# Re-ordering the four instruction lists of a gated cross-attention kernel and taking out five filler matmuls

**Profiler page.** How to read it: one execution, slowest core, us unless ns; L and a number is a source line. 1 busy time by engine, 2 the same in 40 slices (tenths; PEclk the granted TensorE clock), 3 DMA queues, 4 the chain that set the end, 5 groups by cost and what they waited for, 6 DMA issues and landing times.

```text
span 208.0 us, 4505 instructions
## 1 busy us (share of the span) xinstructions
PE 202.8 (98%) x1505; PEld 169.6 (82%) x1505; DVE 148.1 (71%) x529; ACT 130.4 (63%) x414; POOL 71.7 (34%) x74
## 2 busy tenths in 40 slices
PE   7999999999999999999999999999999999999993
PEld 3577868888689899787978988888886799988993
DVE  1789997679967698778698889997479673235310
ACT  3387657849676787674765838979996820168300
...
GB/s 194 325 364 178 3 203 0 5 202 0 3 0 2 0 5 2 3 2 3 0 2 3 0 2 3 0 28 178 2 0 3 0 0 34 48 25 0 21 36 58
DMA packets 9297, 10.06 MB, mean 48 GB/s; under 512 B 1330, under 2 KB 8116, under 8 KB 9268
## 3 DMA queue, kind: packets, MB, share of 16 engines
...
...
## 4 chain that ended last, share of the span: by engine, by line
PE 93%; DVE 3%; ACT 1%; issue 1%
PE bank L513 56%; PE bank L1342 8%; PE bank L1314 8%; PE bank L1456 8%; PE bank L1297 3%; PE bank L1352 3%; PE bank L1514 2%; PE bank L1382 2%; ACT expd L764 1%; PE bank L1235 1%; PE bank L1419 1%; PE bank L1222 1%; DVE wkv_lo L1073 1%; PE bank L1274 1%; DVE x_sb L1175 0%
## 5 line engine op out<-in xcount | busy, mean ns | idle before, releaser
L630 POOL TENSOR_TENSOR probs<-expd,row_rcp 128x512 f32<-128x512 f32 x39 | 40.3, 1052 | 54.3 <-DVE row_rcp L1008 49.8
L764 ACT ACTIVATE expd<-expd,neg_max 128x128 f32<-128x128 f32 x128 | 49.6, 392 | 2.4 <-DVE neg_max L998 2.4
L998 DVE CUSTOM_DVE_ANT_0 expd<-bank,mask_bias 128x128 f32<-128x128 f32 x128 | 28.2, 285 | 2.1 <-PE bank L1314 2.1
L513 PE MATMUL bank<-xhT_pair,wq_pair 128*128 128x256 f32 x192 | 26.1, 289 | 0.0
L513 PE MATMUL bank<-wo_pair,oT_pair 128*128 128x256 f32 x192 | 26.0, 287 | 0.0
L513 PEld LDWEIGHTS bank<-xhT_pair,wq_pair 128*128 128x128 f32 x192 | 23.8, 191 | 2.0 <-issue 1.2
L764 ACT ACTIVATION_READ_ACCUMULATOR expd<-expd,neg_max 128x1 f32 x128 | 24.4, 191 | 0.0
L513 PEld LDWEIGHTS bank<-wo_pair,oT_pair 128*128 128x128 f32 x192 | 23.9, 190 | 0.5 <-issue 0.4
L513 PE MATMUL bank<-wq_pair,gelu_pair 128*128 128x256 f32 x192 | 23.6, 283 | 0.1
L513 PEld LDWEIGHTS bank<-wq_pair,gelu_pair 128*128 128x128 f32 x192 | 23.3, 192 | 0.5 <-DVE x_sb L1175 0.4
L1342 PE MATMUL bank<-ident,probs 128*128 128x128 f32 x160 | 21.1, 275 | 0.0
...
## 6 DMA issues: line engine op xcount, KB each, us to landing
...
```

The lines of the kernel that those rows point to most:

```text
L513: last = nc.tensor.matmul(bank_ap, lhs(a), rhs(c), start=start and n == 0, stop=stop and n == 2)
L630: nc.gpsimd.tensor_tensor(probs[:, r, :].rearrange("p (h k) -> p h k", h=hb), expd[:, r, :].rearrange("p (h k) -> p h k", h=hb), row_rcp[: ...
L764: last = nc.scalar.activation(here, here, ACT.Exp, bias=neg_max[:, r, h:h + 1], scale=-1.0, accum_out=row_sum[:, r, h:h + 1])
L998: last = nc.vector.tensor_tensor_reduce(expd[:, r, h * w:(h + 1) * w], SC[n % 2][:, h * w:(h + 1) * w], mask_bias[:, first:first + w], -1. ...
```

**Starting point.**

| | before |
|---|---|
| time, median of 3 | 209.85 us |
| span of the profiled execution | 208.0 us |
| TensorE matmul busy | 202.8 us (98%), 1505 matmuls |
| TensorE weight loads busy | 169.6 us (82%) |
| VectorE busy | 148.1 us (71%) |
| ScalarE busy | 130.4 us (63%) |
| GpSimd busy | 71.7 us (34%) |
| chain that ended last | TensorE 93%, VectorE 3%, ScalarE 1%, issue 1% |
| granted TensorE clock | 1.00, and 0.98 from 180 us on |

**Reference program.**

```python
# x (4,256,256), ctx (4,512,128), mask (4,512), True where memory is valid only past the sequence's length
mem = einsum('bme,de->bmd', ctx, W_mem)                       # layer 0
attn = softmax(einsum('bnd,bmd->bnm', x, mem) / sqrt(256))
c = einsum('bnm,bmd->bnd', attn, mem)
x = x + sigmoid(concat([x, c]) @ W_gate + b_gate) * c
x = x * rsqrt(mean(x*x) + 1e-6) * norm_w
qn = layernorm(x, g, b)                                       # layer 1, 16 heads of 64
q, (k, v) = qn @ Wq / 8, split(ctx @ Wkv)
o = softmax(where(mask, q @ k.T, -big)) @ v
x = x + tanh(attn_gate) * (o @ Wo)
x = x + tanh(ff_gate) * (gelu(layernorm(x, g2, b2) @ W1) @ W2)
```

**Change tried.** The fillers go, with the constant and the view that fed them. All four lists behind `("branch", ...)` are in another order; the set of the other stages is the same. (An entry such as `("wo", 0, 0)` for VectorE or `("splitk",)` for GpSimd is one for which that engine issues nothing.) The rest of the lists differs in the same manner as what is shown.

```diff
-DUMMIES = (3, 2)
 TENSOR_ORDER = (
-    ("branch", "PE"), ("dummy", 0), ("v", "hot", 0, 0), ("dummy", 1), ("v", "hot", 0, 1), ("ctxT", 1),
-    ("spread", "ctx", 0, 0), ("weights",), ("u", 0), ("gatemem",), ("k", "hot", 0), ("ctxT", 2), ("xT", 1),
-    ("k", "hot", 1), ("gate", 0), ("k", "hot", 2), ("y", 1), ("v", "hot", 1, 0), ("k", "hot", 3), ("k", "hot", 4),
+    ("branch", "PE"), ("v", "hot", 0, 0), ("ctxT", 1), ("ctxT", 2), ("v", "hot", 0, 1), ("spread", "ctx", 0, 0),
+    ("weights",), ("u", 0), ("gatemem",), ("k", "hot", 0), ("k", "hot", 1), ("k", "hot", 2), ("xT", 1), ("gate", 0),
+    ("v", "hot", 1, 0), ("v", "hot", 1, 1), ("y", 1), ("v", "hot", 2, 0), ("scores", "ctx", 1, 0), ("k", "hot", 3),
...
-    ("spread", "head", 1, 3), ("q", 2, 1), ("spread", "ctx", 3, 0), ("wo", 1, 0), ("scores", "head", 2, 1),
-    ("u", 3), ("av", 1, 2), ("scores", "head", 2, 2), ("gate", 3), ("av", 1, 3), ("spread", "head", 2, 0),
+    ("scores", "head", 2, 0), ("av", 1, 1), ("spread", "head", 1, 3), ("wo", 1, 0), ("spread", "ctx", 3, 0),
+    ("scores", "head", 2, 1), ("av", 1, 2), ("u", 3), ("v", "hot", 3, 1), ("spread", "head", 2, 0), ("gate", 3),
+    ("wo", 1, 1), ("scores", "head", 2, 2), ("av", 1, 3), ("spread", "head", 2, 1), ("q", 2, 3), ("wo", 1, 2),
...
-    ("spread", "head", 3, 3), ("wo", 3, 0), ("ff1", 0, 4), ("ff1", 0, 3), ("av", 3, 2), ("ff1", 0, 5),
-    ("ff1", 0, 6), ("av", 3, 3), ("ff1", 0, 7), ("wo", 3, 1), ("wo", 3, 2), ("h2T", 1, 0), ("wo", 3, 3),
-    ("ff2", 0, 0), ("ff2", 0, 1), ("ff2", 0, 2), ("h2T", 1, 1), ("ff2", 0, 3), ("ff1", 1, 0), ("ff1", 1, 1),
+    ("spread", "head", 3, 3), ("ff1", 0, 6), ("ff1", 0, 7), ("av", 3, 2), ("h2T", 1, 0), ("wo", 3, 1), ("wo", 3, 2),
+    ("av", 3, 3), ("ff2", 0, 0), ("wo", 3, 3), ("ff2", 0, 1), ("ff2", 0, 2), ("h2T", 1, 1), ("ff2", 0, 3),
...
 SCALAR_ORDER = (
-    ("wmem",), ("xT", 0), ("xpair",), ("y", 0), ("branch", "ACT"), ("exp", "ctx", 0, 0), ("hotpair",),
-    ("v", "hot", 0, 0), ("splitk",), ("spread", "ctx", 0, 0), ("weights",), ("u", 0), ("gatemem",), ("splitq", 0),
+    ("wmem",), ("xT", 0), ("xpair",), ("y", 0), ("branch", "ACT"), ("splitv",), ("hotpair",), ("exp", "ctx", 0, 0),
+    ("v", "hot", 0, 0), ("spread", "ctx", 0, 0), ("weights",), ("splitk",), ("splitq", 0), ("u", 0), ("gatemem",),
...
 VECTOR_ORDER = (
-    ("scores", "ctx", 0, 0), ("norm", "ctx", 0, 0), ("v", "hot", 0, 0), ("v", "hot", 0, 1), ("ctxT", 1),
-    ("spread", "ctx", 0, 0), ("hotpair",), ("weights",), ("splitk",), ("u", 0), ("lnq",), ("gatemem",), ("ctxT", 2),
+    ("scores", "ctx", 0, 0), ("hotpair",), ("norm", "ctx", 0, 0), ("v", "hot", 0, 0), ("ctxT", 1), ("ctxT", 2),
+    ("v", "hot", 0, 1), ("spread", "ctx", 0, 0), ("v", "hot", 1, 0), ("weights",), ("splitk",), ("u", 0), ("lnq",),
...
 POOL_ORDER = (
-    ("branch", "POOL"), ("norm", "ctx", 0, 0), ("splitv",), ("rms", 0), ("norm", "ctx", 1, 0), ("splito", 0),
-    ("splito", 1), ("xhat", 0), ("norm", "head", 0, 0), ("norm", "head", 0, 1), ("rms", 1), ("norm", "head", 0, 2),
+    ("branch", "POOL"), ("norm", "ctx", 0, 0), ("splitv",), ("rms", 0), ("splitk",), ("norm", "ctx", 1, 0),
+    ("splito", 0), ("splito", 1), ("norm", "head", 0, 0), ("xhat", 0), ("norm", "head", 0, 1), ("rms", 1),
...
-        busy = ident[:, :].bitcast(BF16)
...
-                    elif kind == "dummy":
-
-                        for _ in range(DUMMIES[st[1]]):
-                            nc.tensor.matmul(SPREAD[1][:, 0:N], busy[:, 0:P], busy[:, :], start=True, stop=True)
```

More of the change, by code:

```diff
@@ new lines @@
+    ("branch", "PE"), ("v", "hot", 0, 0), ("ctxT", 1), ("ctxT", 2), ("v", "hot", 0, 1), ("spread", "ctx", 0, 0),
+    ("weights",), ("u", 0), ("gatemem",), ("k", "hot", 0), ("k", "hot", 1), ("k", "hot", 2), ("xT", 1), ("gate", 0),
+    ("v", "hot", 1, 0), ("v", "hot", 1, 1), ("y", 1), ("v", "hot", 2, 0), ("scores", "ctx", 1, 0), ("k", "hot", 3),
+    ("k", "hot", 4), ("k", "hot", 5), ("xhT", 0), ("k", "hot", 6), ("k", "hot", 7), ("xT", 2),
+    ("spread", "ctx", 1, 0), ("q", 0, 0), ("u", 1), ("scores", "head", 0, 0), ("q", 0, 1), ("q", 0, 2),
@@ new lines @@
+    ("scores", "head", 0, 1), ("gate", 1), ("scores", "head", 0, 2), ("spread", "head", 0, 0), ("q", 0, 3),
+    ("v", "hot", 2, 1), ("av", 0, 0), ("scores", "head", 0, 3), ("y", 2), ("v", "hot", 3, 0),
+    ("spread", "head", 0, 1), ("scores", "ctx", 2, 0), ("xhT", 1), ("ctxT", 3), ("wo", 0, 0),
+    ("spread", "head", 0, 2), ("q", 1, 0), ("q", 1, 1), ("av", 0, 1), ("scores", "head", 1, 0), ("xT", 3),
+    ("spread", "head", 0, 3), ("q", 1, 2), ("spread", "ctx", 2, 0), ("av", 0, 2), ("scores", "head", 1, 1),
@@ new lines @@
+    ("q", 1, 3), ("u", 2), ("scores", "head", 1, 2), ("av", 0, 3), ("gate", 2), ("y", 3), ("wo", 0, 1), ("wo", 0, 2),
+    ("spread", "head", 1, 0), ("scores", "head", 1, 3), ("av", 1, 0), ("xhT", 2), ("scores", "ctx", 3, 0),
+    ("wo", 0, 3), ("spread", "head", 1, 1), ("q", 2, 0), ("q", 2, 2), ("q", 2, 1), ("spread", "head", 1, 2),
+    ("scores", "head", 2, 0), ("av", 1, 1), ("spread", "head", 1, 3), ("wo", 1, 0), ("spread", "ctx", 3, 0),
+    ("scores", "head", 2, 1), ("av", 1, 2), ("u", 3), ("v", "hot", 3, 1), ("spread", "head", 2, 0), ("gate", 3),
@@ new lines @@
+    ("wo", 1, 1), ("scores", "head", 2, 2), ("av", 1, 3), ("spread", "head", 2, 1), ("q", 2, 3), ("wo", 1, 2),
+    ("xhT", 3), ("av", 2, 0), ("scores", "head", 2, 3), ("wo", 1, 3), ("q", 3, 0), ("q", 3, 1), ("h2T", 0, 0),
+    ("scores", "head", 3, 0), ("av", 2, 1), ("spread", "head", 2, 2), ("q", 3, 2), ("spread", "head", 2, 3),
+    ("av", 2, 2), ("scores", "head", 3, 1), ("wo", 2, 0), ("wo", 2, 1), ("spread", "head", 3, 0),
[7 rows of a table added]
+)
+SCALAR_ORDER = (
+    ("wmem",), ("xT", 0), ("xpair",), ("y", 0), ("branch", "ACT"), ("splitv",), ("hotpair",), ("exp", "ctx", 0, 0),
+    ("v", "hot", 0, 0), ("spread", "ctx", 0, 0), ("weights",), ("splitk",), ("splitq", 0), ("u", 0), ("gatemem",),
+    ("v", "hot", 0, 1), ("splitq", 1), ("k", "hot", 0), ("xT", 1), ("k", "hot", 1), ("k", "hot", 2), ("gate", 0),
+    ("v", "hot", 1, 0), ("fuse", 0), ("y", 1), ("mask",), ("v", "hot", 1, 1), ("v", "hot", 2, 0),
+    ("exp", "ctx", 1, 0), ("k", "hot", 3), ("v", "hot", 2, 1), ("k", "hot", 4), ("k", "hot", 5), ("xhT", 0),
+    ("k", "hot", 6), ("xT", 2), ("spread", "ctx", 1, 0), ("splito", 0), ("rms", 0), ("rms", 1), ("u", 1),
+    ("splito", 1), ("exp", "head", 0, 0), ("gate", 1), ("exp", "head", 0, 1), ("spread", "head", 0, 0), ("fuse", 1),
+    ("exp", "head", 0, 2), ("av", 0, 0), ("y", 2), ("v", "hot", 3, 0), ("spread", "head", 0, 1), ("xhT", 1),
+    ("exp", "head", 0, 3), ("exp", "ctx", 2, 0), ("k", "hot", 7), ("av", 0, 1), ("spread", "head", 0, 2),
+    ("spread", "head", 0, 3), ("xT", 3), ("exp", "head", 1, 0), ("spread", "ctx", 2, 0), ("av", 0, 2),
+    ("exp", "head", 1, 1), ("u", 2), ("gate", 2), ("fuse", 2), ("av", 0, 3), ("y", 3), ("spread", "head", 1, 0),
+    ("exp", "head", 1, 2), ("xhT", 2), ("av", 1, 0), ("exp", "head", 1, 3), ("exp", "ctx", 3, 0),
+    ("spread", "head", 1, 1), ("spread", "head", 1, 2), ("av", 1, 1), ("spread", "head", 1, 3), ("exp", "head", 2, 0),
+    ("spread", "ctx", 3, 0), ("u", 3), ("av", 1, 2), ("exp", "head", 2, 1), ("rms", 2), ("spread", "head", 2, 0),
+    ("gate", 3), ("fuse", 3), ("av", 1, 3), ("exp", "head", 2, 2), ("av", 2, 0), ("xhT", 3), ("exp", "head", 2, 3),
+    ("spread", "head", 2, 1), ("split1", 0), ("av", 2, 1), ("spread", "head", 2, 2), ("h2T", 0, 0),
+    ("exp", "head", 3, 0), ("spread", "head", 2, 3), ("split1", 1), ("av", 2, 2), ("exp", "head", 3, 1), ("av", 2, 3),
+    ("h2T", 0, 1), ("spread", "head", 3, 0), ("exp", "head", 3, 2), ("av", 3, 0), ("spread", "head", 3, 1),
[5 rows of a table added]
+)
@@ new lines @@
+VECTOR_ORDER = (
+    ("wmem",), ("any",), ("xT", 0), ("ctxT", 0), ("xpair",), ("flag",), ("branch", "DVE"), ("ctxT", "hot"),
+    ("scores", "ctx", 0, 0), ("hotpair",), ("norm", "ctx", 0, 0), ("v", "hot", 0, 0), ("ctxT", 1), ("ctxT", 2),
+    ("v", "hot", 0, 1), ("spread", "ctx", 0, 0), ("v", "hot", 1, 0), ("weights",), ("splitk",), ("u", 0), ("lnq",),
+    ("gatemem",), ("k", "hot", 0), ("k", "hot", 1), ("splitq", 0), ("splitq", 1), ("xT", 1), ("gate", 0),
+    ("v", "hot", 1, 1), ("rms", 0), ("scores", "ctx", 1, 0), ("xhat", 0), ("k", "hot", 2), ("k", "hot", 3),
+    ("norm", "ctx", 1, 0), ("k", "hot", 4), ("k", "hot", 5), ("k", "hot", 6), ("xhT", 0), ("spread", "ctx", 1, 0),
+    ("xT", 2), ("k", "hot", 7), ("q", 0, 0), ("u", 1), ("scores", "head", 0, 0), ("q", 0, 1), ("q", 0, 2),
+    ("norm", "head", 0, 0), ("wo", 0, 0), ("v", "hot", 2, 0), ("scores", "head", 0, 1), ("gate", 1),
+    ("scores", "head", 0, 2), ("norm", "head", 0, 1), ("spread", "head", 0, 0), ("q", 0, 3), ("v", "hot", 2, 1),
+    ("rms", 1), ("scores", "head", 0, 3), ("xhat", 1), ("v", "hot", 3, 0), ("av", 0, 0), ("norm", "head", 0, 2),
+    ("spread", "head", 0, 1), ("xhT", 1), ("ctxT", 3), ("scores", "ctx", 2, 0), ("norm", "head", 0, 3), ("q", 1, 0),
```

(54 more changed lines are left out.)

**Predicted.** TensorE was taken to bound the kernel, with 93% of the chain. Terms of -0.2, -0.5, +0.6 and +0.6 us gave about +0.5, less some 0.3 for small waits: 210.05 us, between 208.4 and 212.0.

**Outcome.** The kernel needs nearly the same time, 0.48% more.

The changed kernel takes 210.94 us (median; 210.3 to 212.38) against 209.77 us (209.34 to 212.43) before: 1.17 us more by the medians, a ratio of 1.0048 with a 95% interval from 1.0026 to 1.0071. It is slower by about half a per cent. Medians here are of all executions, while the ratios leave out those that fell in a slower state of the chip.

The account below looks back on a forecast made before the run.

Parts of the forecast that it names:

- The last layernorm: At the end, the last output projection moves behind one ff2 product; two ff2 products cover 5.9 of 6.3 us: about 0.6 us lost.
- The context tiles in the head: Behind the branch, TensorE idles from about 10.7 to 12.0 us; first spread about 1.0 us later, 0.6 us lost.
- the fillers: Behind the branch, five fillers of some 0.55 us go, but they stood in a wait.
- The clock: Near 11 us, the new gap with no fillers could cost some clock; no size given.
- The changes from partial to full tiles: In TensorE's list, 19 such changes where the old has 22, at 0.15 to 0.2 us each: 0.5 us gained.
- The small waits elsewhere: Elsewhere in the kernel, at places not named, small waits shrink: some 0.3 us gained.
- the stretch where the chain left TensorE: Around 46 to 50 us, with ScalarE's exponentials in the chain while TensorE worked beside them: 0.2 us gained.
- The engines kept apart: VectorE and GpSimd, off the path: operations that stop slowing each other return nothing unless TensorE waited for them.

**Why the prediction was right in its range and wrong in its steps.**

The forecast was 210.05 us and 0.2 us more than before (+0.5, less 0.3 for small waits); measured are 210.94 us against 209.77 us, a ratio of 1.0048 (1.0026 to 1.0071). The side and the range held. The size was a sixth of what came, and the side was right partly by luck: a loss of 0.6 us was booked for the head, which ended no later, gains of 0.3 us for small waits and 0.5 us for fewer changes of tile were booked that did not come, and the loss that came instead was not seen.

**The main cause.** The new order behind the head costs TensorE 1.38 us: from the first query product to the second half's first ff1 product it takes 149.18 us, and 147.80 us in the kernel before. That is no matter of the head: with the changed head over the old lists the stretch took 147.79 us and the kernel 209.77 us (ratio to the kernel before 0.998, 0.994 to 1.002); with the old head under the changed lists it took 149.18 us again. 0.67 us of it fall ahead of the first ff1 product and 0.71 us behind. For the first 72.16 us behind the first query product the two orders are level, with the same stages done; the loss begins there.

**What it consists of.** Read from start to next start of TensorE's stages, four things carry about 1.2 of the 1.38 us; no run isolates one of them. The `av` stage (softmax times values) at 118.5 us takes 1.24 us instead of 1.02, as the next scores wait for queries that VectorE copies behind a layernorm pass: 0.2 us. In the same part, up to the first ff1 product, partial tiles are entered from transposes five times and from a gate, query or output product once, in the old order twice and four times; at 0.17 against 0.10 us each, prices that are read below, that is an estimate of 0.2 us. The transposes at 151.7 us take 1.13 us instead of 0.85, as the next ff1 product needs a bank that ScalarE's first gelu must read, and that gelu comes late: 0.3 us. And the last transposes wait 0.65 us for the affine result of the last layernorm, net 0.5 us, since an older wait of theirs goes. Three of the four are stages of TensorE that come before the other engines' lists are ready for them. The remaining 0.2 us were not placed. Not every wait of the new order is a loss: the value product ahead of the first `av` is followed by a wait of 0.2 us, but so it was in the old order, where the scores stood behind it (0.54 and 0.53 us from the start of its last matmul to the next stage), and the two kernels are level there.

**The last layernorm.** The forecast put a new wait of about 0.6 us here, because one ff2 product no longer covers it. The trace has 0.65 us. What was left out is that the transposes, before, met another wait at that place, for a bank that VectorE had to read: they took 0.74 us to the next stage, and now 0.41. So 0.33 us come back and the net is near 0.5 us (the three ff2 products, the transposes and the fourth product: 12.89 us against 12.36).

**The context tiles in the head.** The step said that the first `spread` would start 1.0 us later and that 0.6 us would be lost. The first half is near right: measured from the branch it starts 0.84 us later (3.56 against 2.72 us), behind a wait of 0.97 us. The second half fails: from that `spread` to the first query product the new order takes 20.60 us and the old 21.59, so the head ends 0.15 us shorter in spite of the wait. The wait itself was priced well: in two profiles of kernels with the same head in which the tiles had come in time, it took 23.51 and 23.60 us instead of 24.16. What was missing is that the new head is 0.7 to 0.8 us shorter without it than the old one's 24.31. One transpose stage (0.33 us) was already done; the rest comes from the grouping of products. Ahead of the first query stage both orders have eight key products and three more value products; in the old order they stand in ten groups and take 8.94 us, in the new in five and take 8.19. The forecast followed the wait and never summed the stretch behind it. With the value product taken from behind the wait the kernel took 210.95 us, no less than the changed one. Without the fillers and otherwise as before it took 209.75 us: they were free, as forecast. The clock did not suffer either: with the gap and no fillers the granted clock of the changed kernel was 1.00 from 10 to 20 us.

**The changes from partial to full tiles.** The step counted 19 instead of 22 and put 0.5 us on the gain side, at 0.15 to 0.2 us each. The count is right, the price was too high, and it was read at one side of a change only. It came from two pieces of the chain, 1.02 and 0.87 us; from start to next start, eight transposes with a query or output product behind them take 0.85 us where a partial stage stands ahead of them and 0.79 us where none does, so leaving partial tiles costs them 0.06 us. A query product takes 1.54 us behind a partial stage and 1.44 behind an output product, 0.10 us. At these prices three changes fewer are worth 0.2 to 0.3 us. Entering partial tiles costs as well, and more: the eight transposes take 0.97 us to the next start with `av` or `scores` behind them, and 0.79 with a query or output product; an output product behind transposes takes 1.60 us ahead of scores and 1.50 otherwise. Such entries from transposes and other full fp32 stages went from 8 to 10 between the first head scores and the first ff2 product, while entries of all kinds fell. The page TensorEngine Tiling (Array Packing) of the Trainium skill, Key Properties, has it that a change of the tiling mode drains TensorE. The trace agrees for both directions, with 0.06 to 0.10 us on leaving and 0.10 to 0.18 us on entering.

**The small waits elsewhere.** The forecast took 0.3 us off for them, without naming one. They grew by about 0.5 us (0.22 at 118.5 us and 0.28 at 151.7 us). Together with the gain of 0.5 us for fewer changes of tile, this is what made the sum too small. The 0.2 us given to the stretch where the chain left TensorE, around 46 to 50 us, did not come either: TensorE gained 0.04 us there.

**The engines kept apart.** The forecast said that operations of VectorE and GpSimd which stop slowing each other return nothing unless TensorE waits for them. VectorE's busy time fell by 2.1 us and GpSimd's by 1.8 us, as meant, and TensorE was not sooner. The room was bought with lateness: VectorE's two W1 subtractions now stand together (2.35 us) ahead of the last maxima, and ScalarE's last exponentials end 1.7 us later against the first query product. With the old end behind the changed middle, TensorE waited 0.6 us for the last units there, and the kernel took 211.46 us. That the subtractions alone make them late is read from the timeline; the run that moved them earlier (214.84 us) stalled VectorE for 1.73 us on ScalarE's half of W1, so it neither shows nor refutes it. What stays open is which lists would keep the changed middle and be on time.

**Why one engine's list can't be mended alone.** Four kernels moved single stages of TensorE or VectorE away from a wait that had been seen. With the head's value product ahead of its wait nothing changed (210.95 us); the other three lost, the move of the subtractions among them. The last output projection put back ahead of ff2 took 213.89 us, with a wait of 2.5 us on VectorE's halves. Three small moves on TensorE took 212.13 us, the first of them trading 0.15 us of wait for 0.8.
